# An attention block with a gated feed-forward: another way into the loop and another order at the end

### What is the reference?

```python
qkv = x @ w_attn + b_attn;  q, k, v = split(qkv)
att = softmax(causal(q @ k.T / sqrt(8)))           # per sequence and head, 512x512
x   = layernorm(x + (att @ v) @ w_proj + b_proj)
xr, xk = (mu * x + (1 - mu) * x_prev for mu in (mu_r, mu_k))   # x_prev: the row before
x   = layernorm(x + sigmoid(xr @ W_r.T) * (relu(xk @ W_k.T) ** 2 @ W_v.T))
```

### What was edited?

It has three parts; the loop itself is almost untouched.

**Ahead of the loop.** Queries and keys are multiplied into two banks of their own (`mx_ps[0]`, `mx_ps[1]`), with weights whose columns are in another order (`w_first`), so that group 0's two slots are the first 32 channels. Each band is stacked by two transfers: group 0's slots (32 channels) on a semaphore of their own, and later the other six slots (96 channels). PE waits for the first kind before unit 0, and for the second before unit 10. The biases arrive as one row (`b_row`), which DVE reorders on one partition by ten copies, PE turns by four one-column transposes and DVE copies to `b_cols`. ACT and DVE copy one half of `xT` each, from two banks. The reordered `w_q` and `w_k` for later sequences are now made by ACT. Five small loads (`w_o`, `b_v`, `b_o`, `mu`) go from SPq to ACTq, behind the stacking. The first clearing of sequence 1's rows of `q_st` is left out, since they are zeroed once anyway.

**Idle products.** `turn_idle` multiplies zeros, 128x128 by 128x512 in bf16, into a bank that nobody reads then: 7 at the start, and 5, 9 and 2 at three places after the loop. ACT also activates one column of the zeros at its start.

**The tail's products** of the two halves stand in another order.

```diff
+        def stack_piece(eng, which, part, slots, done):
+            st, part_of, zeroed = ((q_st[0], q_part, q_zeroed), (k_st[0], k_part, k_zeroed))[which]
+            eng.wait_ge((high, mid, low)[part][which], 1)
+            eng.wait_ge(zeroed, 1)
+            rows = slice(slots[0] * P // STACKED, (slots[-1] + 1) * P // STACKED)
+            for band, band_part in enumerate((Q_PARTS, K_PARTS)[which]):
+                if band_part == part:
+                    eng.dma_start(st[band::BANDS, slots[0]:slots[-1] + 1, :], part_of[rows, part, :]).then_inc(done, 16)
...
 # SP, ahead of the loop
-            load_bias(sp, b_q, 0, b_q_loaded)
...
-            stack_part(sp, 0, 0, 0)
...
-            stack_part(sp, 0, 1, 0)
-            stack_part(sp, 0, 2, 0)
+            sp.dma_start(b_row[:, :], b_attn[0:2 * C].rearrange("(a n) -> a n", a=1)).then_inc(b_row_loaded, 16)
...
+            first_slots(sp, 0, 0)
+            first_slots(sp, 1, 0)
+            first_slots(sp, 0, 2)
+            first_slots(sp, 1, 2)
+            other_slots(sp, 0, 0)
...
 # PE, before unit 0 and unit 10
-                if unit % PER_SEQ == 0:
-                    wait(pe, q_stacked, b * Q_DMAS + Q_DMAS)
+                if unit == 0:
+                    wait(pe, first_stacked, FIRST_DMAS)
+                if unit == STEPS or unit and unit % PER_SEQ == 0:
+                    wait(pe, q_stacked, q_dmas(b + 1))
                     wait(pe, k_stacked, b * K_DMAS + K_DMAS)
...
 # PE, ahead of the loop
+            pe.wait_ge(idle_ready, 1)
+            turn_idle(7)
             pe.wait_ge(ident_ready, 2)
-            x_transposed(-1, 0)
-            pe.wait_ge(w_qk_ready, 4)
-            queries(-1)
-            keys(-1)
+            pe.wait_ge(b_rows_ready, 10)
+            for i in range(4):
+                last = pe.transpose(pv_ps[:, i:i + 1], b_turn[:, i, :], ident[0:1, 0:1])
+            last.then_inc(b_turned, 1)
+            pe.wait_ge(xin_loaded[0], 16)
+            for half in range(2):
+                for t in half_tiles(half):
+                    last = pe.transpose((sh_ps, ex_ps[0])[half][:, t * P:(t + 1) * P], x_in[0][:, t, :], ident[:, :])
+                last.then_inc(x_turned[half], 1)
+            pe.wait_ge(xT_first, 2)
+            for i, w in enumerate(w_first):
+                pe.wait_ge(w_first_ready, 3 * i + 3)
+                mm(mx_ps[i][:, :], w[:, :], xT[:, :], start=True, stop=True).then_inc(first_full[i], 1)
             values(-1)
...
 # DVE, ahead of the loop
+            dve.tensor_copy(b_cols[:, :], pv_ps[:, 0:4]).then_inc(b_cols_ready, 1)
+            dve.wait_ge(x_turned[1], 1)
+            dve.tensor_copy(xT[:, HALF:T], ex_ps[0][:, HALF:T]).then_inc(xT_first, 1)
             first_rests(0)
+            first_rests(1)
             first_lows(0)
-            dve.wait_ge(b_k_loaded, 64)
-            first_rests(1)
             first_lows(1)
...
 # PE, after the loop
+            turn_idle(2)
+            tail_ffn_in(0)
+            tail_gate(0)
+            tail_ffn_in(1)
+            tail_ffn_out(0)
+            tail_gate(1)
+            tail_ffn_out(1)
```

More of the change, by code:

```diff
@@ L45 @@
 BANDS = 8
+FIRST_SLOTS = 2
 MAX_BAND, MAX_STEP = len(Q_PARTS), 32
@@ L160, in block_kernel @@
         ident = sb("ident", [P, P])
+        idle = sb("idle", [P, T], BF16)
+        idle_copy = sb("idle_copy", [P, 1], BF16)
+        w_first = [sb(f"w_first{i}", [P, C]) for i in range(2)]
+        b_row = sb("b_row", [1, 2 * C])
+        b_turn = sb("b_turn", [1, 4, C])
+        b_cols = sb("b_cols", [P, 4])
         mask_wide = sb("mask_wide", [P, T])
@@ L293, in wait_read, with first_slots, other_slots @@
             wait(eng, sh_read, SHARED_USES[b, name])
[L295 to L302, removed]
+        def stack_piece(eng, which, part, slots, done):
[6 more added lines that the diff above has]
+                    eng.dma_start(st[band::BANDS, slots[0]:slots[-1] + 1, :], part_of[rows, part, :]).then_inc(done, 16)
+        def first_slots(eng, which, part):
+            stack_piece(eng, which, part, range(FIRST_SLOTS), first_stacked)
+        def other_slots(eng, which, part):
+            stack_piece(eng, which, part, range(FIRST_SLOTS, STACKED), (q_stacked, k_stacked)[which])
         def stack_part(eng, which, part, b):
@@ L496, in weighted_values, with turn_idle @@
                     last.then_inc(pv_done, 1)
+            def turn_idle(times):
+                for _ in range(times):
+                    mm(ex_ps[2][:, :], idle[:, 0:P], idle[:, :], start=True, stop=True)
             def project(step_b, b):
@@ L576, in _ @@
                 last.then_inc(proj_half, 1)
+            turn_idle(9)
             for half in range(2):
@@ L591, in _, with tail_ffn_out @@
                 last.then_inc(r_half, 1)
-            for half in range(2):
+            def tail_ffn_out(half):
                 pe.wait_ge(kact_half, half + 1)
@@ L859, in first_lows @@
             def first_lows(i):
-                _, part, rest, _ = q_and_k[i]
+                part, rest = q_and_k[i]
                 dve.wait_ge(mid[i], 1)
                 dve.tensor_tensor(part[:, 2, :], rest[:, :], part[:, 1, :], ALU.subtract).then_inc(low[i], 1)
-            dve.memset(q_st[0][:, 0:STACKED // 2, :].bitcast(U32), 0).then_inc(q_zeroed, 1)
-            dve.wait_ge(w_in_loaded, 16)
-            for i, w in enumerate((w_q, w_k)):
+            dve.memset(idle[:, :].bitcast(U32), 0).then_inc(idle_ready, 1)
@@ L873, in _ @@
-            dve.memset(q_st[0][:, STACKED // 2:STACKED, :].bitcast(U32), 0).then_inc(q_zeroed, 1)
-            dve.wait_ge(b_q_loaded, 64)
+                    dve.tensor_copy(b_turn[:, 2 + i, half].rearrange("r (d g i) -> r d g i", d=HD, g=SLOTS),
+                                    b_row[:, i * C:(i + 1) * C][:, half].rearrange("r (i g d) -> r d g i", d=HD, g=SLOTS)
+                                    ).then_inc(b_rows_ready, 1)
+            dve.wait_ge(w_in_loaded, 16)
+            for i in range(2):
+                first_order(w_first[i][:, :], w_in[:, i * C:(i + 1) * C], w_first_ready)
```

123 lines of the change are left out of this document (77 added, 46 removed).

### What does the profiler show before the change?

How to read it: one execution, slowest core, us unless ns; L and a number is a source line. 1 busy time by engine, 2 the same in 40 slices (tenths; PEclk the granted TensorE clock), 3 DMA queues, 4 the chain that set the end, 5 groups by cost and what they waited for, 6 DMA issues and landing times.

```text
span 336.4 us, 7733 instructions
## 1 busy us (share of the span) xinstructions
PE 285.6 (85%) x2423; PEld 118.3 (35%) x2423; DVE 281.1 (84%) x1278; ACT 250.9 (75%) x499; POOL 211.7 (63%) x356
## 2 busy tenths in 40 slices
PE   3448888999799989998999799978999898879652
PEld 1202332335244424442344235343434352323341
DVE  3359884999999999999999899999999999940565
ACT  2200793779897989798979888999889887678240
POOL 8200282449588867887688748875888588356622
PEclk9999995899999999999999979999999999987957
DMA  2470041115111521143114411242115200010011
GB/s 59 121 144 2 20 128 49 36 38 141 52 32 34 148 80 34 33 130 96 35 34 117 110 33 34 65 123 77 32 46 134 81 4 1 3 54 14 1 31 31
DMA packets 33137, 20.49 MB, mean 61 GB/s; under 512 B 7432, under 2 KB 33096, under 8 KB 33096
## 3 DMA queue, kind: packets, MB, share of 16 engines
q1 hardware_dynamic: 31928, 19.02, 21.5%
q10 hardware_dynamic: 1168, 0.98, 1.3%
HBM read 4.72 MB, written 2.10 MB: 20 GB/s over the span
## 4 chain that ended last, share of the span: by engine, by line
DVE 33%; POOL 23%; PE 15%; issue 12%; ACT 6%; SPq 4%; DMA 3%; ACTq 2%; POOLq 0%; DVEq 0%
DVE masked L781 22%; POOL probs L1018 8%; PE pv_ps L491 4%; POOL mixT L1083 4%; PE ex_ps L475 3%; PE sh_ps L431 3%; DMA k_st<-k_part 2%; ACT probs L620 2%; POOL x_res L1059 2%; SPq L310 2%; POOL rstd L1069 2%; POOL kact L1087 2%; DVE stats L815 2%; SPq L339 2%; ACT x L661 2%
## 5 line engine op out<-in xcount | busy, mean ns | idle before, releaser
L781 DVE CUSTOM_DVE_ANT_0 masked<-mx_ps,mask_wide 128x384 f32<-128x384 f32 (+3 forms) x512 | 217.8, 481 | 12.8 <-PE mx_ps L460 11.9
L620 ACT ACTIVATE probs<-ex_ps 128x512 f32<-128x512 f32 x320 | 172.9, 606 | 35.0 <-PE ex_ps L475 34.5
L460 PE MATMUL mx_ps<-k_st,q_st 64*128 64x384 bf16 (+3 forms) x512 | 110.4, 318 | 12.9 <-DMA k_st<-k_part 7.3
L475 PE MATMUL ex_ps<-q_st,k_st 64*128 64x128 bf16 (+3 forms) x512 | 106.1, 312 | 11.7 <-DMA q_st<-m_turn 6.6
L1018 POOL TENSOR_SCALAR_AFFINE_SELECT probs<-probs 128x512 f32<-128x512 f32 x128 | 80.2, 639 | 38.3 <-ACT probs L620 38.0
L491 PE MATMUL pv_ps<-probs,vals 128*32 128x512 f32 (+3 forms) x1024 | 98.9, 461 | 2.6 <-DVE y_rows L799 1.7
L475 PEld LDWEIGHTS ex_ps<-q_st,k_st 64*128 64x128 bf16 x512 | 34.2, 96 | 99.7 <-ACT probs L620 67.3
L460 PEld LDWEIGHTS mx_ps<-k_st,q_st 64*128 64x128 bf16 x512 | 35.1, 96 | 33.3 <-DVE m_max L781 17.7
L781 DVE DVE_READ_ACCUMULATOR2_ANT m_max<- 128x1 f32 x512 | 42.5, 83 | 0.0
L491 PEld LDWEIGHTS pv_ps<-probs,vals 128*32 128x32 f32 x1024 | 20.9, 110 | 34.2 <-issue 24.8
L1026 POOL CAST m_part<-m_max 128x16 bf16<-128x16 f32 x32 | 6.3, 198 | 31.5 <-DVE m_max L781 31.5
(11 more groups left out here) (122 smaller groups left out, 323.3 us busy)
## 6 DMA issues: line engine op xcount, KB each, us to landing
q_st<-q_part SPq DMA_DIRECT2D x48, 128.0 KB
k_st<-k_part SPq DMA_DIRECT2D x42, 128.0 KB, 2.4
x_in<-in_L_attn_x_dram SPq DMA_DIRECT2D x8, 256.0 KB, 2.8
q_st<-m_turn SPq DMA_DIRECT2D x128, 2.0 KB
x_res<-in_L_attn_x_dram SPq DMA_DIRECT2D x8, 256.0 KB, 2.8
out_dram<-o_sb SPq DMA_DIRECT2D x7, 256.0 KB, 2.5
k_st<-k_part ACTq DMA_DIRECT2D x6, 128.0 KB, 4.0
q_st<-zero_b SPq DMA_DIRECT2D x8, 32.0 KB
```

Of the source, the lines that this page charges most:

```text
L460: last = mm(ps[:, at:at + n], q_st[b % 2][side, slot, t * P:(t + 1) * P], k_st[b % 2][side, slot, 0:n], start=True, stop=True)
L475: last = mm(ps[:, at:at + n], k_st[b % 2][side, slot, t * P:(t + 1) * P], q_st[b % 2][side, slot, t * P:T], start=True, stop=True)
L620: act.activation(dst, src, ACT.Exp, scale=SCALE).then_inc(exp_done, 1)
L781: last = dve.tensor_tensor_reduce(out=masked[unit % len(masked)][:, at:at + n], in0=mx_ps[unit % MX_BANKS][:, at:at + n], in1=mask_wide[:, ...
```

### How fast was the old version?

| | |
|---|---|
| time, median of 3 runs | 335.95 us (335.88 to 336.27) |
| the profiled execution's own time | 338.15 us |
| its span (first to last instruction) | 336.4 us |
| PE busy, share of the span | 285.6 us, 85% |
| DVE busy | 281.1 us, 84% |
| ACT busy | 250.9 us, 75% |
| POOL busy | 211.7 us, 63% |
| first maxima on PE | 21.47 us after the span's start |
| end of the last weighted sum to the span's end | about 20 us |

### What did the forecast say?

The chain of waits ahead of the loop and the handovers after it were taken to bound the kernel; 2.4 and 2.5 us make 4.9 off 335.95, giving 331.0, with 8 in 10 between 327.8 and 333.9.

### What happened to the run time?

The kernel now needs 1.4% less time.

Four executions of the changed kernel took 329.82 to 332.74 us, median 330.74; four of the kernel before beside them 335.88 to 336.81, median 336.11. The ratio is 0.9859, 95% interval 0.9824 to 0.9894. The forecast was 331.0. The intervals here leave out executions more than 1.5% above their kernel's fastest, which leaves only two of six for clear_back and warm_start and three for pool_late; medians and spans of times hold all of them.

What follows compares the result with a forecast made beforehand.

Steps and rivals of the forecast that it cites:

- What bounds the kernel: Ahead of the loop, a chain of waits up to the last stacking transfer; what comes off it comes off the time.
- Seven idle products at no cost: At the start on PE: 3.2 us for seven, ended at 4.6 when x lands, costing nothing.
- third rival: Ahead of the loop: idle products release the clock before the queries, 1.9 us less, 329.1; chance 0.07.
- The bias: Ahead of the loop: bias row lands at 4.6, ten DVE copies take 1.1 us, to 5.7; queries start at 8.05.
- From queries to maxima: Ahead of the loop: queries start at 8.05, last issue at 16.9, landing 2.0, first maxima at 19.05.
- first rival: Ahead of the loop: transfers gain nothing, landing stays 4.29, first part brings 0.1, time 333.4; chance 0.14.
- The covers of the other slots: At unit 10: other slots land at 23.0 to 25.3, PE wants them about 25.2; covered, hardly so at the high bound.
- The tail: After the loop: idle products keep the clock, half 0's `gated` starts at 326.6 instead of 329.13, 2.5 us earlier.
- second rival: After the loop: the clock falls all the same, 0.3 gained instead of 2.5, time 333.2; chance 0.14.
- The loop: Starts 2.4 us earlier, own length taken as unchanged; low-clock stretch the unknown, 0 to 3.4 us either way.
- fourth rival: In the loop: the low-clock stretch goes as its waits meet another moment, up to 3.4 us less, 327.6; chance 0.11.
- last rival: Whole kernel: nothing shows, landing as before, clock fallen, bias late by 0.6, time 335.9; chance 0.03.

Runs made afterwards that it cites:

- clear_back: The changed kernel with the first clearing of `q_st[1]` put back; median 331.71 us, ratio 0.9757 to the kernel before.
- warm_start: pool_late plus nine idle products ahead of the first maxima and one behind each maxima of the first 18 units; median 332.43 us, ratio 0.9757.
- pool_late: The changed kernel with POOL's large memsets (mask, values, `k_st[1]`) put behind the keys' low part; median 328.51 us, ratio 0.9676 to the kernel before.
- pool_late_again: pool_late timed a second time, on one chip with the changed kernel; median 326.79 us against 329.98 for the changed kernel.
- no_head_idle: The changed kernel without the seven idle products at the start; median 331.57 us, ratio 0.9858 to the kernel before.
- whole_slots: The changed kernel with each band stacked by one full transfer again, 12 of 128 KB; median 333.47 us, ratio 0.9925 to the kernel before.
- order_no_idle: The changed kernel without the 5, 9 and 2 idle products after the loop, new order kept; median 332.95 us, ratio 0.9889 to the kernel before.
- tail_only: The kernel before with only the idle products behind the loop and the new order of the tail's products; median 332.94 us, ratio 0.9896.
- head_only: The changed kernel with the tail of before: old order, no idle products there; median 335.59 us, ratio 0.9937 to the kernel before.

### Why was the prediction right, point by point?

**What bounds the kernel: right.** The first logits follow the first maxima by 12.0 us in both traces, so what comes off the head's chain comes off the start of the loop.

**Seven idle products at no cost: right**, 3.17 us for the 3.2 worked out, done as the bias lands. That they would release the clock ahead of the queries (third rival) did not happen here: 3.78 for both products. In two of the ten traces with them 1.00 came for a while, and in pool_late_again that was worth 0.8, not 1.9 (see no_head_idle).

**The bias: the step that failed.** "Ten small copies follow on DVE ... From 0.6 to 2.3 in all; I take 1.1: 5.7." They took from 4.39 to 8.93. The landing was right (4.36 for 4.6), and pool_late shows the estimate right for DVE alone (1.2). What I left out is POOL, whose memsets stand at the same time; the trace of the kernel before has them too, from 2.40 to 10.58. The Trainium skill ("SBUF — State Buffer", section "SBUF: two separate sides") has it that VectorE and GpSimd share a pair of ports as a lock, held for a whole instruction while the other blocks fully, and that an fp32 copy within SBUF takes part in this. The trace agrees: copies that took 0.16 and 0.17 alone took 1.85 to 1.89 beside memsets of 1.80 to 1.93. So the queries came at 11.19, 3.1 later than forecast.

**From queries to maxima: 1.3 better than forecast**, 9.7 for 11.0. Queries and keys took 3.78 for 4.12, and ACT issued the queries' two middle transfers while the keys' middle part was being made, not behind it, so that its four were out by 19.12:

```profile
16.52 0.63 ACT L703 ACTIVATE k_part<-k_rest 128x512 bf16<-128x512 f32 x1 [0.30 <-DVE k_rest L936]
16.58 1.26 ACTq L317 DMA_DIRECT2D q_st<-q_part  x2
17.93 1.19 ACTq L317 DMA_DIRECT2D k_st<-k_part  x2
```

The landing was 1.88 for 2.0. What comes last is now SPq, which the forecast had as "not last": the chain runs from the queries' high part through its eight issues (14.08 to 18.75, 0.54 to 0.86 each) and not through the keys. whole_slots shows the split's worth, so the first rival (transfers gain nothing) fell. The head in all: **0.6 for the 2.4 forecast**, since 3.1 came late and 1.3 early.

**The covers of the other slots: held, hardly.** PE waits 0.34 us at 27.21 for them in the changed kernel, with DVE busy throughout, so that it cost nothing.

**The tail: right in size and in cause**, 2.7 for 2.5, `gated` 4.45 after the transposes for 4.5, clock at 1.00. order_no_idle shows that the clock falls without the idle products, so the second rival is what would have come without them. The share was off: I put 0.9 on the order with a fallen clock (0.72), but with the clock kept it is worth some 0.15, or nothing.

**The loop: forecast at nothing, and it was not.** In the medians 5.4 came off; head and tail make 3.3 of it, which leaves 2.0. Ten executions give 2.3 to 2.5 (336.11 or 336.19 less 330.36, less 3.3 or 3.5). So that the sum came out right is in part luck: a head forecast 1.8 too large and a loop taken as fixed nearly cancel. Of the 5.0 us in the profiled pair, 3.5 lie in groups 1 and 2, where the stretch at 0.50 of the earlier trace rows is gone (the prediction read 3.4 there; tail_only, whose head is the old one and which has no low clock there either, puts 2.6 on the clock and leaves 0.9), and 1.4 in group 18, where another is gone; the fourth rival is what happened, in part. Its reason, that a shifted start meets another moment, isn't shown: the same stretch of tail_only, whose head is that of before, is at full clock too.

```profile
50.56:60.80 10.24, 7.60 (x80) 2.42 (x72) 7.80 (x41) 6.87 (x13) 4.33 (x10) 1.00 0.19 48
```

What the traces do show is how much the first low stretch costs. By the column it lasts from 20.11 to 37.18 in the changed kernel and from 19.04 to 42.94 in head_only, with the first logits at 32.8 in both; group 0, from its first exponential to group 1's, takes 8.99 and 10.99. So 5.8 us more of it cost 2.0, a third of a us each, as in the prediction's reading of the earlier trace rows. The eleven traces with the changed head bear this out: the stretch ends 2.8 (warm_start) to 11.3 us (pool_late) after the first logits, and group 0 takes 8.36 to 11.31, in the same order. Where it ends is not the head's doing: before and tail_only, with the same head, take 8.96 and 10.49.

**What stays open.** Groups 1 and 2 take 15.0 to 15.6 us in all eleven traces with the changed head, 16.23 in tail_only, which has no low clock there, and 18.85 before; it isn't the clearing. Part of it stands on SPq: the second key transfer of sequence 1 takes 1.82 us to issue before and 1.22 in tail_only, and 0.60 to 0.64 in all eleven, and the chain to group 2's first logits in tail_only runs through it. Why that issue is long there wasn't found. And how much the loop of a kernel gains on average: by the medians it is nothing in head_only, 0.9 in tail_only and 2.0 to 2.5 with both, where one kernel's executions lie up to 10 us apart.

Two of the prediction's side sums don't come out: half of the stated bounds gives some 330.1 to 333.3 as the forecast's own range, not 329.5 to 332.6, and the terms of the last rival make 336.15, not 335.9. Neither moves the forecast.

### What carries over to other kernels?

When a change puts small copies within SBUF on DVE into the head, look at what POOL does in that stretch, memsets for later use above all: put them behind the chain. Idle products that keep PE's clock through a tail of handovers were worth 2.6 us here and cost nothing, and made a better order of the real products almost worthless; ahead of the loop they brought 0.8 at best and nothing as a rule, and between the loop's first products they did harm. Split what the loop waits for first from what it needs later: the quarter-size transfer landed 3.0 us sooner than the full one.

### What did the runs show of the hardware?

POOL's memsets hold DVE's copies within SBUF, but not everything on DVE. A memset on DVE is not held; whole_slots, at the start:

```profile
1.56 1.76 DVE L936 MEMSET q_st<- 128x2048 uint32 x1 [0.38 <-issue]
...
2.40 1.79 POOL L1189 MEMSET k_st<- 128x2048 uint32 x1
```

They overlap by 0.9 us and neither gets longer. Nor are copies held that read PSUM (`pv_ps`, `ex_ps`), in the same trace:

```profile
8.94 1.91 POOL L1176 MEMSET vals<- 128x2048 f32 x1
9.03 0.14 DVE L949 COPY b_cols<-pv_ps 128x4 f32<-128x4 f32 x1
9.09 0.40 DVE L951 COPY xT<-ex_ps 128x256 f32<-128x256 f32 x1
```

The clock column can't be read until it first changes. In tail_only it is 1.00 from 20.11 to 37.18 and from 50.56 to 60.80:

```profile
20.11:37.18 17.07, 14.05 (x50) 4.44 (x52) 14.76 (x73) 2.31 (x6) 0.83 (x4) 1.00 0.13 29
```

yet the same product takes 0.60 in the first and 0.39 in the second (in the kernel before, a product of this shape takes 0.60 at 36.38 and 0.39 at 43.58):

```profile
36.45 0.60 PE L477 MATMUL ex_ps<-q_st,k_st 64*128 64x512 bf16 x1
...
53.72 0.39 PE L477 MATMUL ex_ps<-q_st,k_st 64*128 64x512 bf16 x1
```

Where the column has fallen to 0.50 before, as in the changed kernel (0.58 at 27.21, 0.39 at 51.14), it says the same as the durations.

And one kernel's executions on one core spread far more than the kernel before's let expect: 324.61 to 332.09 us in six of pool_late, 325.42 to 335.58 in six of clear_back, 334.04 to 338.40 in seventeen of the kernel before on the first of these chips.
